# Turning gathered rows with DMA moves and 32x32 VectorE turns in place of TensorE transposes

## The chip, the cores and the metric

The kernel runs on one core of a Trainium2 chip. The metric is the device time of one execution in microseconds. Before the change three executions took 1135.97, 1136.03 and 1137.70 us; the median is 1136.03. The core has five engines that work side by side, each through its own list in order: TensorE (PE, matmuls and transposes into PSUM), VectorE (DVE), ScalarE (ACT), GpSimd (POOL, here the issuer of indirect DMAs) and SyncE (SP, here the issuer of plain DMAs). 16 DMA engines move the data. Engines meet at semaphores.

## The reference

x is 4 x 512 tokens of 512 features. After a layer norm the result is x plus two branches: a decaying scan over the tokens between two 512x512 projections, and a mixture of experts:

```python
scores = jax.nn.softmax(x2d @ wg_router.T, axis=-1)
topk_w, topk_idx = jax.lax.top_k(scores, TOP_K)             # 6 of 32 experts per token
...
g = jnp.einsum('ecd,edf->ecf', xe, w_gate)                  # xe: the rows routed to each expert
u = jnp.einsum('ecd,edf->ecf', xe, w_up)                    # d = 512, f = 352
ye = jnp.einsum('ecf,efd->ecd', jax.nn.silu(g) * u, w_down)
y = jnp.sum(y_tok.reshape(T, TOP_K, D) * topk_w[..., None], axis=1)
sh = jax.nn.silu(x2d @ ws_gate) * (x2d @ ws_up) @ ws_down   # two shared halves for all tokens
return y + sh
```

All of it is float32. The kernel gets that precision from reduced-precision products: it splits each operand into a high and a low part and multiplies three times (hi·hi, lo·hi, hi·lo).

## The kernel before, in words

The work after the scan branch goes in 40 units u: eight units for the shared halves (units 0 to 7: four groups of 512 tokens, two halves of the width each) and 32 routed units (8 to 39), one per expert, in the order of the experts' load. The routed experts of ranks 0 to 15 have four blocks of up to 128 gathered rows (448 down to 392 rows in all), those of ranks 16 to 31 three blocks (384 down to 360). That makes 16 x 4 + 16 x 3 = 112 blocks.

TensorE's list in unit u is gate_up(u, 0), down(u-1, 2), gate_up(u, 1), down(u, 0), gate_up(u, 2), down(u, 1): the 352 inner columns are worked in three chunks. Matmuls contract over the partitions, so the gathered rows, which lie one row per partition, must first stand with features on the partitions. For that x_T(nxt, t) (L1037) stands four times between those parts: block t of the next unit, four transposes of 128x128 into the PSUM tile p_tx, with feature 4p + c on partition p in chunk c. ScalarE copies p_tx to xT_hi (xt_hi, L727), VectorE subtracts to get xT_lo (xt_lo, L1471). One p_tx serves all blocks, so x_T waits for the xT_lo of the block before.

GpSimd gathers (gather, L511): for each block one indirect DMA fetches rows of xn_rows from HBM into xe, which has two halves of four blocks, for even and odd units. It gathers for u + 2 once the blocks of unit u are turned (s_tx), then it scatter-adds the output rows of u - 1 into out.

SyncE loads an expert's weights (rank_set, L377): gate, up and two pieces of down, into one of two raw buffers, as soon as ScalarE and VectorE have split what the buffer held (s_w). This falls into the unit three before the one that uses the weights; ScalarE's w_hi and VectorE's w_lo of them are made in the unit before it. The new code below is ordered by the same means: each engine's list is written out by hand in these loops, and semaphores do the rest.

VectorE's list in a routed unit: mult(3u) (first product of silu(gate) and up), xT_lo, w_lo of gate, output rows, hT_lo of the first chunk, more xT_lo and w_lo, mult(3u+1), w_lo of down, xT_lo, hT_lo of the second chunk (which down(u, 1) waits for), xT_lo, and then the last chunk.

Of the kernel before, what the change touches and what calls it, by code (L numbers as in the profile page):

```python
# [14 lines left out]
P = 128  # L15
# [4 lines left out]
DC = D // P  # L20
# [32 lines left out]

HALF = P // 2
MAINB = HEAVY * NB_BIG + (E - HEAVY) * NB_SMALL
XMAX = 64
# [16 lines left out]
def blocks(u):  # L73
    return TPB if u < SH else NB_BIG if rank_of(u) < HEAVY else NB_SMALL
# [6 lines left out]
def blocks_before(u):  # L81

    return sum(blocks(i) for i in range(SH, u))


# [27 lines left out]
def build(nc, x, w_in, w_out, decay, bias, wg, w_gate, w_up, w_down, ws_gate, ws_up, ws_down, out,  # L113
          xn_rows, table):
    with ExitStack() as ctx:
# [6 lines left out]
        def sem(name):  # L122
            return ctx.enter_context(nc.semaphore(name))
# [13 lines left out]
        xT_hi = [at(f"xT_hi{i}", [P, DC, S], F32R, 2 * RAW + 2 * i * XT) for i in range(2)]  # L137
        xT_lo = [at(f"xT_lo{i}", [P, DC, S], F32R, 2 * RAW + (2 * i + 1) * XT) for i in range(2)]
        first4 = at("first4", [P, 4, D], F32, 2 * RAW)
        scan = at("scan", [P, DC, S], F32, 2 * RAW + 2 * XT)  # L140
# [50 lines left out]

        xe = xnT[:, 0:2].rearrange("p b c s -> p (b c) s")
        y_sb = [rows[:, i, :] for i in range(4)]
# [74 lines left out]
        s_gi = sem("extra_index_staged")  # L268
        s_gat = [[sem(f"gathered{i}_{t}") for t in range(4)] for i in range(2)]
        s_scat = sem("scattered")  # L270
        s_turn = sem("pool_turn")
# [71 lines left out]
        def _(sp):  # L343
# [108 lines left out]
        def _(pool):  # L452
# [58 lines left out]
            def gather(u):  # L511
                for t in range(blocks(u)):
                    n, col = block_rows(u, t), column(u, t)
# [21 lines left out]
            for i in range(4):  # L535
                pool.wait_ge(s_xns[i], 16 * TILES // 4)
            pool.wait_ge(s_xt, 2)
            gather(SH)
            gather(SH + 1)
            for u in range(SH, UNITS):  # L540
                if u + 2 < UNITS:
                    pool.wait_ge(s_tx, blocks_before(u + 1))
                    gather(u + 2)
                if u == SH + 1:
                    for i in range(4):
                        pool.wait_ge(s_sst[i], 16 * TPB)
                if u > SH:
                    scatter(u - 1)
# [8 lines left out]
            with pool.If(more > 0):  # L557
                with pool.Fori(0, more) as k:
# [4 lines left out]
                    wait(s_gi, 3 * k + 3)  # L563
                    wait(s_tx, k + XB_ALL)
                    pool.indirect_dma_start(
                        out=xe[:, 0, :], out_offset=None, in_=xn_rows[:, :],
                        in_offset=bass.IndirectOffsetOnAxis(ap=gidx[:], axis=0),
                        bounds_check=ROWS - 1).then_inc(s_gat[0][0], 16)
                    wait(s_ya, k + 2 * E + 1)
# [7 lines left out]
        def _(act):  # L577
# [149 lines left out]
            def xt_hi(u, t):  # L727
                i = blocks_before(u) + t
                n = block_rows(u, t)
                act.wait_ge(s_tx, i + 1)  # L730
                copy(xT_hi[u % 2][:, :, t * P:t * P + n],
                     p_tx[:].rearrange("p (c t) -> p c t", c=DC)[:, :, 0:n]).then_inc(s_xth, 1)

# [63 lines left out]
            with act.If(more > 0):  # L797
                with act.Fori(0, more) as k:
# [3 lines left out]
                    for j in range(SPLITS):  # L802
                        copy(split_part(w_hi, 0, j), raw_part(0, j)).then_inc(s_wh, 1)
                    act.wait_ge(s_tx, k + XB_ALL + 1)
                    copy(xT_hi[0][:, :, 0:P], p_tx[:].rearrange("p (c t) -> p c t", c=DC)
# [23 lines left out]
        def _(pe):  # L829
# [206 lines left out]

            def x_T(u, t):  # L1037
                i = blocks_before(u) + t
                pe.wait_ge(s_gat[u % 2][t], 16 * (rank_of(u) // 2 + 1))
                if i == 0:  # L1040
                    pe.wait_ge(s_tab, 5)
                else:
                    pe.wait_ge(s_xt, B + i)
                for c in range(DC):
                    last = t_.transpose(p_tx[:, c * P:(c + 1) * P], xe[:, 4 * (u % 2) + t, c::DC],  # L1045
                                        ident[:])
                last.then_inc(s_tx, 1)

            def table_T():
# [8 lines left out]
            for u in range(UNITS):  # L1058
                nxt = u + 1 if SH <= u + 1 < UNITS else None
                gate_up(u, 0)  # L1060
                if u == 0:
                    out_proj(3)
                if nxt is not None:
                    x_T(nxt, 0)
                if u > 0:
                    down(u - 1, 2)
                if nxt is not None:
                    x_T(nxt, 1)
                gate_up(u, 1)
                if nxt is not None:  # L1070
                    x_T(nxt, 2)
                down(u, 0)
                if nxt is not None and blocks(nxt) > 3:
                    x_T(nxt, 3)
                gate_up(u, 2)
                if u == SH - 2:
                    table_T()
                down(u, 1)
# [4 lines left out]
            with pe.If(more > 0):  # L1083
                with pe.Fori(0, more) as k:
                    pe.wait_ge(s_gat[0][0], 16 * k + 16 * (E // 2 + 1))
                    pe.wait_ge(s_xt, k + B + XB_ALL)
# [36 lines left out]
        def _(dve):  # L1123
# [345 lines left out]
            dve.wait_ge(s_biasl, 16)  # L1469

            def xt_lo(u, t):  # L1471
                i = blocks_before(u) + t
                n = block_rows(u, t)
                dve.wait_ge(s_xth, B + i + 1)
                low(xT_lo[u % 2][:, :, t * P:t * P + n],
                    p_tx[:].rearrange("p (c t) -> p c t", c=DC)[:, :, 0:n],
                    xT_hi[u % 2][:, :, t * P:t * P + n]).then_inc(s_xt, 1)

# [48 lines left out]
            for u in range(UNITS):  # L1527
# [7 lines left out]
                if nxt is not None:  # L1535
                    xt_lo(nxt, 0)
                if split is not None:
                    w_lo_piece(split, GATE)
                if u > SH:
                    y_out(u - 1, 1)  # L1540
                if u > 0:
                    h_lo(3 * u)
                if u > SH and blocks(u - 1) > 3:
                    y_out(u - 1, 3)
# [11 lines left out]
                if u < SH - 2 and u % 2 == 0:  # L1556
                    xg_lo(u // 2 + 1)
                mult(3 * u + 1)
                if split is not None:
                    w_lo_piece(split, DOWN)  # L1560
                if nxt is not None:
                    xt_lo(nxt, 2)
                h_lo(3 * u + 1)
                if nxt is not None and blocks(nxt) > 3:
# [72 lines left out]
```

## Time and profile before

| | |
|---|---|
| median of three executions | 1136.03 us |
| the profiled execution's own time | 1135.81 us |
| its span in the trace | 1134.0 us |
| TensorE busy | 1014.0 us, 89% of the span |
| VectorE, ScalarE, GpSimd busy | 609.3, 472.9, 442.3 us (54%, 42%, 39%) |
| transposes of gathered rows (L1045) | 448 matmuls, from 424.7 to 1088.6 us |
| DMA | 155.37 MB, 65,800 packets |

Busy time is a mean over very different stages. Up to about 310 us come the norm, the scan branch, the routing and a stretch in which TensorE gets its instructions slowly; up to 424 us the shared units; from there to 1116 us the routed units, and at the end the last scatters. A row of the timeline gives start, duration, engine, line, operation with output and input, shape and count, and in brackets the idle time before it with what ended it. A matmul's duration reaches into the next one, so the pace of TensorE is read from the starts.

### The profile page before, as it was taken

Reading aid. Unit: us, or ns where it says so; the run is one execution under the profiler, and the core shown is the slowest. Engines: PE = TensorE matmul, PEld = TensorE weight load, DVE = VectorE, ACT = ScalarE, POOL = GpSimd, SP = SyncE. Lnnn points to the kernel's source line nnn. Section 1 sums busy time; section 2 is a strip of 40 time slices with the busy share of each in tenths; the row PEclk is TensorE's granted clock in tenths of the full one; section 3 lists DMA queues with packets and bytes.
Section 4 is the critical chain, followed back from the end, with each engine's and each line's share of the span. In section 5 each row is a group of like instructions: output and inputs, shape, how many; then the busy total and the mean of one; then the engine's idle time right before and its main releaser. Section 6 shows DMA issues by size and latency. Waiting matters only on the chain.

```text
span 1134.0 us, 14305 instructions
## 1 busy us (share of the span) xinstructions
PE 1014.0 (89%) x5043; PEld 902.6 (80%) x5044; DVE 609.3 (54%) x1009; ACT 472.9 (42%) x810; POOL 442.3 (39%) x350
## 2 busy tenths in 40 slices
PE   5999897622399999999999999999999999999993
PEld 5997786411188878889999999999999999999992
DVE  5778789100043335665566556655646565565651
ACT  4533331000022224554565456545656464555541
POOL 3000007777400013255455545543644444354522
PEclk9899898755599999999999999999999999999997
DMA  7406161000042022677667766775775867676623
GB/s 277 150 24 222 54 212 55 1 1 1 7 151 75 1 92 79 231 171 204 172 140 169 207 165 145 175 210 142 162 235 147 236 157 208 178 198 191 156 29 51
DMA packets 65800, 155.37 MB, mean 137 GB/s; under 512 B 10916, under 2 KB 12964, under 8 KB 65728
## 3 DMA queue, kind: packets, MB, share of 16 engines
q0 software_dynamic: 26704, 54.35, 24.7%
q1 hardware_dynamic: 37632, 97.66, 24.7%
q10 hardware_dynamic: 1392, 2.43, 0.6%
q8 instruction: 41, 0.67, 0.3%
q14 instruction: 31, 0.25, 0.1%
HBM read 113.56 MB, written 40.85 MB: 136 GB/s over the span
## 4 chain that ended last, share of the span: by engine, by line
PE 80%; DVE 8%; issue 8%; DMA 2%; ACT 1%; POOL 0%; DVEq 0%; POOLq 0%; ACTq 0%
PE p_gu L865 14%; PE p_gu L866 13%; PE p_gu L867 13%; PE p_y L865 9%; PE p_y L866 8%; PE p_y L867 8%; PE p_tx L1045 5%; PE p_gu L945 3%; PE p_gu L943 3%; DVE w_lo L1133 2%; DMA raw<-L_attn_W_in 1%; PE p_y L851 1%; PE p_y L1011 1%; PE p_y L1009 1%; DVE scan L1379 1%
## 5 line engine op out<-in xcount | busy, mean ns | idle before, releaser
L528 POOL DMA_INDIRECT out<-rows,ids x112 | 213.7, 1908 | 299.8 <-ACT rows L588 247.2
L865 PE MATMUL p_gu<-xT_hi,w_hi 128*128 128x512 f32 (+12 forms) x800 | 287.3, 359 | 13.4 <-issue 13.3
L866 PE MATMUL p_gu<-xT_lo,w_hi 128*128 128x512 f32 (+12 forms) x800 | 283.2, 354 | 17.4 <-issue 17.4
L867 PE MATMUL p_gu<-xT_hi,w_lo 128*128 128x512 f32 (+12 forms) x800 | 283.5, 354 | 14.1 <-issue 14.0
L514 POOL DMA_INDIRECT xnT<-xn_rows,ids x112 | 118.5, 1058 | 187.7 <-DVE wts L1518 118.1
L865 PE MATMUL p_y<-w_hi,hT_hi 128*128 128x512 f32 (+1 forms) x384 | 158.5, 413 | 17.4 <-issue 8.9
L866 PEld LDWEIGHTS p_gu<-xT_lo,w_hi 128*128 128x128 f32 x800 | 151.7, 190 | 27.4 <-issue 18.7
L502 POOL DMA_INDIRECT slot_table<-pay,slot_i x96 | 99.4, 1036 | 189.0 <-DVE slot_i L1303 160.1
L865 PEld LDWEIGHTS p_gu<-xT_hi,w_hi 128*128 128x128 f32 x800 | 152.2, 190 | 26.1 <-issue 17.2
L867 PEld LDWEIGHTS p_gu<-xT_hi,w_lo 128*128 128x128 f32 x800 | 151.5, 189 | 26.5 <-issue 19.6
L632 ACT ACTIVATE sg<-p_gu 128x512 f32<-128x512 f32 (+24 forms) x120 | 62.1, 517 | 258.4 <-PE p_gu L867 181.7
L1325 DVE TENSOR_TENSOR h_sb<-sg,p_gu 128x512 f32<-128x512 f32 (+12 forms) x80 | 47.1, 589 | 226.4 <-PE p_gu L867 131.5
L1133 DVE TENSOR_TENSOR w_lo<-raw,w_hi 128x1024 fp32r<-128x1024 f32 (+2 forms) x136 | 163.3, 1222 | 5.2 <-ACT w_hi L588 4.1
L866 PE MATMUL p_y<-w_lo,hT_hi 128*128 128x512 f32 (+1 forms) x384 | 152.6, 398 | 8.9 <-issue 8.9
L867 PE MATMUL p_y<-w_hi,hT_lo 128*128 128x512 f32 (+1 forms) x384 | 152.6, 397 | 8.9 <-issue 8.9
L588 ACT ACTIVATE w_hi<-raw 128x1024 fp32r<-128x1024 f32 (+2 forms) x136 | 140.0, 1058 | 9.4 <-PE p_y L867 9.4
L588 ACT ACTIVATE hT_hi<-h_sb 128x384 fp32r<-128x384 f32 (+9 forms) x120 | 64.7, 539 | 94.1 <-DVE h_sb L1325 58.8
L865 PEld LDWEIGHTS p_y<-w_hi,hT_hi 128*128 128x128 f32 (+1 forms) x384 | 74.3, 194 | 31.9 <-issue 10.1
L588 ACT ACTIVATE xT_hi<-p_tx 128x512 fp32r<-128x512 f32 (+3 forms) x112 | 61.1, 546 | 87.2 <-PE p_tx L1045 87.0
L867 PEld LDWEIGHTS p_y<-w_hi,hT_lo 128*128 128x128 f32 (+1 forms) x384 | 73.4, 191 | 26.1 <-issue 10.1
L866 PEld LDWEIGHTS p_y<-w_lo,hT_hi 128*128 128x128 f32 (+1 forms) x384 | 73.8, 192 | 22.3 <-issue 10.1
L1133 DVE TENSOR_TENSOR hT_lo<-h_sb,hT_hi 128x384 fp32r<-128x384 f32 (+9 forms) x120 | 68.9, 574 | 31.3 <-ACT hT_hi L588 30.7
(178 smaller groups left out, 1267.5 us busy)
## 6 DMA issues: line engine op xcount, KB each, us to landing
raw<-L_ffn_w_gate SPq DMA_DIRECT2D x32, 704.0 KB
raw<-L_ffn_w_up SPq DMA_DIRECT2D x32, 704.0 KB
raw<-L_ffn_w_down SPq DMA_DIRECT2D x32, 512.0 KB
out<-rows SPq DMA_DIRECT2D x28, 256.0 KB, 2.8
xring<-L_attn_x SPq DMA_DIRECT2D x24, 256.0 KB, 4.2
raw<-L_ffn_w_down SPq DMA_DIRECT2D x32, 192.0 KB
xn_rows<-rows SPq DMA_DIRECT2D x16, 256.0 KB, 4.2
xring<-out SPq DMA_DIRECT2D x16, 256.0 KB, 3.9
```

Source lines behind the costliest of these rows:

```text
L502: pool.indirect_dma_start(out=table[:, :], in_=pay[:, c, :], in_offset=None, out_offset=bass.IndirectOffsetOnAxis(ap=slot_i[:, c:c + 1], a ...
L514: pool.indirect_dma_start(out=xe[0:n, 4 * (u % 2) + t, :], out_offset=None, in_=xn_rows[:, :], in_offset=bass.IndirectOffsetOnAxis(ap=ids[ ...
L528: pool.indirect_dma_start(out=out[:, :], in_=y_sb[t][0:n, :], in_offset=None, out_offset=bass.IndirectOffsetOnAxis(ap=ids[0:n, col:col + 1 ...
L588: return a.activation(dst, src, ACT.Copy, scale=scale)
L632: a.activation(sg[0:k, 0:n], p_gu[2 * q % 3][0:k, 0:n], ACT.Silu).then_inc(s_sg, 1)
L865: t_.matmul(dst, stat[0], mov[0], start=first, stop=False)
L866: t_.matmul(dst, stat[0], mov[1], start=False, stop=False)
L867: return t_.matmul(dst, stat[1], mov[0], start=False, stop=last)
L943: t_.matmul(dst[:, 0:n], w_nar[:, s, kc, :], x[0][:, kc, 0:n], start=(kc == 0), stop=False)
L1045: last = t_.transpose(p_tx[:, c * P:(c + 1) * P], xe[:, 4 * (u % 2) + t, c::DC], ident[:])
L1133: return v.tensor_tensor(dst, src, hi, ALU.subtract)
L1325: v.tensor_tensor(h_sb[0:k, 0:n], sg[0:k, 0:n], p_gu[(2 * q + 1) % 3][0:k, 0:n], ALU.mult).then_inc(s_h, 1)
```

## The change

x_T is taken out of TensorE's list. In its place:

- SyncE, in quarters(u), waits for all gathers of unit u and then issues 16 DMAs inside SBUF. The DMA (a_, b) takes from the rows b·32 to b·32+31 of every block the features a_·128 to a_·128+127 and puts them on partitions a_·32 to a_·32+31 of a second buffer xq, as piece b. One piece is 128 floats (512 bytes).
- VectorE, in squares(u, t), turns 32x32 squares from xq to xT_raw: partition a_·32+j, features in four strides, becomes partition a_·32+i with feature 4(a_·32+i) + s in chunk s. So features are on the partitions as before. xT_raw lies where xT_lo lies and is overwritten by it.
- xt_hi and xt_lo read xT_raw instead of p_tx. ScalarE waits for the square turns (s_sq).
- GpSimd's gather waits for xT_lo (s_xt) instead of the transposes, and gathers whole multiples of 32 rows. xe moves to the other half of xnT, its old place holds xq; the first gather thus waits for all four groups of shared tokens (s_xt at 4).

```diff
@@ tensors
-        xe = xnT[:, 0:2].rearrange("p b c s -> p (b c) s")
+        xe = xnT[:, 2:4].rearrange("p b c s -> p (b c) s")
+        xq = [xnT[:, i].rearrange("p t (b d) -> p t b d", d=P) for i in range(2)]
@@ SyncE
+            def quarters(u):
+                par, last = u % 2, blocks(u) - 1
+                for t in range(blocks(u)):
+                    sp.wait_ge(s_gat[par][t], 16 * (rank_of(u) // 2 + 1))
+                for a_ in range(QUARTERS):
+                    for b in range(QUARTERS):
+                        n = blocks(u) if b * SQ < block_rows(u, last) else last
+                        sp.dma_start(xq[par][a_ * SQ:(a_ + 1) * SQ, 0:n, b, :],
+                                     xe[b * SQ:(b + 1) * SQ, 4 * par:4 * par + n, a_ * P:(a_ + 1) * P]
+                                     ).then_inc(s_xq[par], 16)
             for t in range(TPB, TILES):
+                if t == TILES - TPB:
+                    quarters(SH)
+                    quarters(SH + 1)
                 store_shared(t)
...
             for r in range(2, E):
+                quarters(SH + r)
                 rank_set(r, SPLITS * r)
@@ GpSimd
-            pool.wait_ge(s_xt, 2)
+            pool.wait_ge(s_xt, B)
...
-                    pool.wait_ge(s_tx, blocks_before(u + 1))
+                    pool.wait_ge(s_xt, B + blocks_before(u + 1))
                     gather(u + 2)
@@ ScalarE, xt_hi
-                act.wait_ge(s_tx, i + 1)
+                act.wait_ge(s_sq, i + 1)
@@ TensorE: x_T and its four calls in the unit loop are gone
@@ VectorE
+            def squares(u, t):
+                n = gather_rows(u, t)
+                if t == 0:
+                    dve.wait_ge(s_ud, 3 * (u - 1))
+                    dve.wait_ge(s_xq[u % 2], 16 * QUARTERS * QUARTERS * (rank_of(u) // 2 + 1))
+                v.transpose(
+                    xT_raw[u % 2][:, :, t * P:t * P + n].rearrange("p s (b j) -> p b s j", j=SQ),
+                    xq[u % 2][:, t, 0:n // SQ, :].rearrange("p b (i s) -> p b s i", s=DC)
+                ).then_inc(s_sq, 1)
```

VectorE's list, from the first product of the routed unit with 432 rows on (its first hT_lo part is of 384 columns). Before:

```order
L1325 TENSOR_TENSOR h_sb<-sg,p_gu 128x432
L1133 TENSOR_TENSOR xT_lo_55<-p_tx,xT_hi_53 128x4x128
L1133 TENSOR_TENSOR w_lo<-raw,w_hi 128x1024
L1492 TENSOR_SCALAR rows<-p_y,wts 128x512
L1133 TENSOR_TENSOR hT_lo<-h_sb,hT_hi 128x384
L1133 TENSOR_TENSOR hT_end<-h_sb,hT_end 128x48
L1488 SCALAR_TENSOR_TENSOR rows<-p_y,wts,rows 56x512
L1133 TENSOR_TENSOR xT_lo_55<-p_tx,xT_hi_53 128x4x128
```

The same stretch of VectorE's list now:

```order
L1334 TENSOR_TENSOR h_sb<-sg,p_gu 128x432
L1486 STREAM_TRANSPOSE xT_raw_57<-xnT 128x4x4x32
L1142 TENSOR_TENSOR w_lo<-raw,w_hi 128x1024
L1142 TENSOR_TENSOR xT_lo_55<-xT_raw_57,xT_hi_53 128x4x128
L1512 TENSOR_SCALAR rows<-p_y,wts 128x512
L1142 TENSOR_TENSOR hT_lo<-h_sb,hT_hi 128x384
L1142 TENSOR_TENSOR hT_end<-h_sb,hT_end 128x48
L1486 STREAM_TRANSPOSE xT_raw_57<-xnT 128x4x4x32
L1508 SCALAR_TENSOR_TENSOR rows<-p_y,wts,rows 56x512
L1142 TENSOR_TENSOR xT_lo_55<-xT_raw_57,xT_hi_53 128x4x128
```

The STREAM_TRANSPOSE rows are the square turns; xq is shown as xnT, in which it lies. The first turn stands right behind the first product, and w_lo of gate has changed places with the first xT_lo.

SyncE's list between two weight loads of routed experts. Before, one load follows the other (TENSOR_LOAD reads the expert's number):

```order
L378 TENSOR_LOAD rank_eid
L378 ISA x2
L355 ISA
L355 DMA raw<-L_ffn_w_gate 128x1408
L355 DMA raw<-L_ffn_w_up 128x1408
L361 DMA raw<-L_ffn_w_down 128x2x512
L363 ISA
L363 DMA raw<-L_ffn_w_down 96x512
L378 TENSOR_LOAD rank_eid
```

Now, with the last and the first of the quarters around one load:

```order
L458 DMA xnT<-xnT 32x4x128 x2
L458 DMA xnT<-xnT 32x3x128 x2
L392 TENSOR_LOAD rank_eid
L392 ISA x2
L369 ISA
L369 DMA raw<-L_ffn_w_gate 128x1408
L369 DMA raw<-L_ffn_w_up 128x1408
L375 DMA raw<-L_ffn_w_down 128x2x512
L377 ISA
L377 DMA raw<-L_ffn_w_down 96x512
L458 DMA xnT<-xnT 32x4x128 x2
L458 DMA xnT<-xnT 32x3x128 x2
```

Each load of weights is now behind the 16 quarters of the same expert and so behind the wait for its gathers.

## Rows read from the trace of the kernel before

**Rows 1.** The page, part 4: shares of the chain that ended last, by engine.

```profile
PE 80%; DVE 8%; issue 8%; DMA 2%; ACT 1%; POOL 0%; DVEq 0%; POOLq 0%; ACTq 0%
```

**Rows 2.** Busy time by stretch: PE, PEld, DVE, ACT, POOL, PEclk, DMA share, GB/s.

```profile
562.00:584.60 22.60, 22.52 (x119) 20.79 (x118) 13.29 (x22) 12.27 (x24) 11.77 (x8) 1.00 0.66 160
885.10:904.60 19.50, 19.50 (x108) 18.35 (x107) 11.76 (x18) 10.76 (x18) 8.94 (x6) 1.00 0.71 193
```

**Rows 3.** Timeline, TensorE, one big unit: start, duration, engine, line, operation.

```profile
561.94 0.35 PE L865 MATMUL p_gu<-xT_hi,w_hi 128*128 128x416 f32 x1
...
577.18 0.39 PE L1011 MATMUL p_y<-w_lo,hT_end 128*128 128x512 f32 x1
577.65 0.72 PE L1045 MATMUL p_tx<-ident,xnT 128*128 128x128 f32 x4
...
578.40 0.35 PE L866 MATMUL p_gu<-xT_lo,w_hi 128*128 128x416 f32 x1
...
581.98 0.40 PE L865 MATMUL p_y<-w_hi,hT_hi 128*128 128x512 f32 x1
...
584.51 0.35 PE L865 MATMUL p_gu<-xT_hi,w_hi 128*128 128x416 f32 x1
```

**Rows 4.** Timeline, TensorE, one small unit.

```profile
885.14 0.33 PE L865 MATMUL p_gu<-xT_hi,w_hi 128*128 128x384 f32 x1
...
889.33 0.63 PE L1045 MATMUL p_tx<-ident,xnT 128*128 128x128 f32 x4
...
890.03 0.39 PE L866 MATMUL p_y<-w_lo,hT_hi 96*128 96x512 f32 x1
...
902.58 0.39 PE L865 MATMUL p_y<-w_hi,hT_hi 128*128 128x512 f32 x1
```

**Rows 5.** Timeline, VectorE, the same big unit.

```profile
566.68 0.59 DVE L1325 TENSOR_TENSOR h_sb<-sg,p_gu 128x416 f32<-128x416 f32 x1 [3.43 <-PE p_gu L867]
...
577.89 0.18 DVE L1133 TENSOR_TENSOR hT_end<-h_sb,hT_end 128x32 fp32r<-128x32 f32 x1
```

**Rows 6.** Timeline, VectorE, the same small unit.

```profile
890.63 0.69 DVE L1133 TENSOR_TENSOR xT_lo<-p_tx,xT_hi 128x512 fp32r<-128x512 f32 x1 [0.49 <-ACT xT_hi L588]
...
896.80 0.55 DVE L1325 TENSOR_TENSOR h_sb<-sg,p_gu 128x384 f32<-128x384 f32 x1 [0.40 <-issue]
...
899.54 0.55 DVE L1133 TENSOR_TENSOR hT_lo<-h_sb,hT_hi 128x384 fp32r<-128x384 f32 x1
```

**Rows 7.** Instructions on the tile p_tx: duration ns min/median/max, first and last start.

```profile
L1145 DVE COPY xnT<-p_tx x8: 682/684/692, 10.7 to 69.2; 128x512 f32<-128x512 f32 x8
```

**Rows 8.** The same view for line 1379, the scan.

```profile
L1379 DVE TENSOR_TENSOR_SCAN scan<-dec,q_sb x16: 1190/1224/1228, 31.4 to 130.3; 128x512 f32<-128x512 f32 x16
```

**Rows 9.** Timeline, GpSimd: a gather behind another.

```profile
580.62 1.04 POOL L514 DMA_INDIRECT xnT<-xn_rows,ids  x1 [0.31 <-issue]
```

**Rows 10.** The tile xnT: all gathers.

```profile
DMA to landing us min/median/max: 3.0/6.1/8.6
```

**Rows 11.** Timeline, SyncE: four stores, then a weight load.

```profile
454.68 2.12 SPq L426 DMA_DIRECT2D out<-rows  x4
457.81 0.36 SPq L355 DMA_DIRECT2D raw<-L_ffn_w_gate  x1
```

**Rows 12.** Timeline, ScalarE: w_hi of gate in the next small unit.

```profile
907.35 1.05 ACT L588 ACTIVATE w_hi<-raw 128x1024 fp32r<-128x1024 f32 x1
```

**Rows 13.** Timeline, unit 7: the last gather for unit 8, and down(7, 0).

```profile
425.12 1.38 POOL L514 DMA_INDIRECT xnT<-xn_rows,ids  x1 [0.30 <-issue]
...
434.63 0.48 PE L865 MATMUL p_y<-w_hi,hT_hi 128*128 128x512 f32 x1
```

**Rows 14.** The page, part 6: output, input, queue, count, KB each, us to landing.

```profile
out<-rows SPq DMA_DIRECT2D x28, 256.0 KB, 2.8
```

**Rows 15.** DMA queue from 200 to 220 us, writes of 8 bytes: packets, MB, share.

```profile
q0 software_dynamic: 480, 0.02, 2.0%
```

**Rows 16.** DMA queue from 456 to 468 us: weights and stores.

```profile
q1 hardware_dynamic: 1379, 4.17, 97.0%
```

More of the change, by code:

```diff
@@ L54 @@
 HALF = P // 2
+SQ = 32
+QUARTERS = P // SQ
 MAINB = HEAVY * NB_BIG + (E - HEAVY) * NB_SMALL
@@ L83, in blocks_before, with gather_rows @@
     return sum(blocks(i) for i in range(SH, u))
+def gather_rows(u, t):
+    return -(-block_rows(u, t) // SQ) * SQ
 def ends_half(u):
@@ L138, in build @@
         xT_lo = [at(f"xT_lo{i}", [P, DC, S], F32R, 2 * RAW + (2 * i + 1) * XT) for i in range(2)]
+        xT_raw = [at(f"xT_raw{i}", [P, DC, S], F32, 2 * RAW + (2 * i + 1) * XT) for i in range(2)]
         first4 = at("first4", [P, 4, D], F32, 2 * RAW)
@@ L269, in build @@
         s_gat = [[sem(f"gathered{i}_{t}") for t in range(4)] for i in range(2)]
+        s_xq = [sem(f"quarters_loaded{i}") for i in range(2)]
+        s_sq = sem("squares_turned")
+        s_xg = sem("extra_gathered")
         s_scat = sem("scattered")
@@ L512, in gather @@
                 for t in range(blocks(u)):
-                    n, col = block_rows(u, t), column(u, t)
+                    n, col = gather_rows(u, t), column(u, t)
                     pool.indirect_dma_start(
@@ L563, in _ @@
                     wait(s_gi, 3 * k + 3)
-                    wait(s_tx, k + XB_ALL)
+                    wait(s_xt, k + B + XB_ALL)
                     pool.indirect_dma_start(
@@ L729, in xt_hi @@
                 n = block_rows(u, t)
-                act.wait_ge(s_tx, i + 1)
+                act.wait_ge(s_sq, i + 1)
                 copy(xT_hi[u % 2][:, :, t * P:t * P + n],
-                     p_tx[:].rearrange("p (c t) -> p c t", c=DC)[:, :, 0:n]).then_inc(s_xth, 1)
+                     xT_raw[u % 2][:, :, t * P:t * P + n]).then_inc(s_xth, 1)
             def y_out(u, t):
@@ L1035, in y_free @@
                     pe.wait_ge(s_yv, dve_y(u - 1, t))
[L1037 to L1047, printed above, removed]
             def table_T():
@@ L1058, in _ @@
             for u in range(UNITS):
-                nxt = u + 1 if SH <= u + 1 < UNITS else None
                 gate_up(u, 0)
@@ L1084, in _ @@
                 with pe.Fori(0, more) as k:
[L1085 removed]
+                    pe.wait_ge(s_xg, 16 * k + 16)
                     pe.wait_ge(s_xt, k + B + XB_ALL)
@@ L1473, in xt_lo @@
                 n = block_rows(u, t)
+                at_ = slice(t * P, t * P + n)
                 dve.wait_ge(s_xth, B + i + 1)
-                low(xT_lo[u % 2][:, :, t * P:t * P + n],
-                    p_tx[:].rearrange("p (c t) -> p c t", c=DC)[:, :, 0:n],
-                    xT_hi[u % 2][:, :, t * P:t * P + n]).then_inc(s_xt, 1)
+                low(xT_lo[u % 2][:, :, at_], xT_raw[u % 2][:, :, at_], xT_hi[u % 2][:, :, at_]
+                    ).then_inc(s_xt, 1)
             def y_out(u, t):
@@ L1535, in _ @@
                 if nxt is not None:
-                    xt_lo(nxt, 0)
+                    squares(nxt, 0)
                 if split is not None:
                     w_lo_piece(split, GATE)
+                if nxt is not None:
+                    xt_lo(nxt, 0)
                 if u > SH:
@@ L1542, in _ @@
                     h_lo(3 * u)
+                if nxt is not None:
+                    squares(nxt, 1)
                 if u > SH and blocks(u - 1) > 3:
@@ L1557, in _ @@
                     xg_lo(u // 2 + 1)
+                if nxt is not None:
+                    squares(nxt, 2)
                 mult(3 * u + 1)
@@ L1562, in _ @@
                     xt_lo(nxt, 2)
+                if nxt is not None and blocks(nxt) > 3:
+                    squares(nxt, 3)
                 h_lo(3 * u + 1)
```

12 lines of the change are left out of this document (2 added, 10 removed).

## The prediction

> **What bounds the kernel now.** I read the chain of waits first: 80% of the time to the end is TensorE's, and no other engine has a tenth [rows 1]. Then the busy time by stretch, for one expert of four blocks and one of three (below: a big and a small unit; 16 of each): TensorE is busy 22.5 of 22.6 us and 19.5 of 19.5, at a granted clock of 1.00 (its 2.4 GHz level), while VectorE has 13.3 and 11.8 and the 16 DMA engines are busy 0.66 and 0.71 of the time [rows 2]. So from about 425 us on TensorE alone sets the pace, and what leaves its queue is gained until something else is late. Two things have little room: VectorE, which works in order and gets the new turns, and the DMA engines, which get the move of the quarters. For both I walked one unit through the timeline.
>
> **What TensorE loses.** A group of four transposes stands between two runs of matmuls. In the small unit the group starts at 889.33 and the second matmul behind it at 890.03, 0.70 later, where one matmul step is 0.23 (eleven of them from 581.98 to 584.51): a group costs 0.47 [rows 3, 4]. The big unit's fourth group also waits: from 577.18 to 578.40 are 1.22 us, of which 0.23 and 0.19 would be there without it, so 0.80 [rows 3]. A big unit loses 3 x 0.47 + 0.80 = 2.2 of 22.57 (561.94 to 584.51) and becomes 20.4; a small one loses 1.4 of 19.5 and becomes 18.1. 16 x 2.2 + 16 x 1.4 = 58 us. Matmuls on both sides stand back to back, so nothing hides these groups and nothing of them can stay.
>
> **What VectorE gets.** The square turns: three of 128x512 per unit, and in big units a fourth of a short block (32 or 64 rows). The trace has no such operation. A copy of 128x512 took 0.68 [rows 7], a subtraction of 384 columns 0.55 [rows 6]; the slowest row of 128x512 is the scan, 1.22 [rows 8]. Ends: 0.55 and 1.22; I take 0.65, nearest to the copy. xT_hi and xT_lo now read SBUF and not PSUM: per column 0.55 for 384 is what 0.68 for 512 is, so nothing, 0.1 each way. The end that matters is hT_lo of the second chunk, which down(u, 1) waits for. Big unit: from 4.7 us into the unit (566.68) VectorE works almost without a gap to 577.89 + 0.18, 16.1 into it [rows 5]. Three turns and a short one add 2.25, but 0.45 of it fills the gap in which the first xT_lo waits for ScalarE (0.49 in the small unit): 17.9. TensorE comes to down(u, 1) at 20.0 today and at 17.8 afterwards. Small unit: end at 900.09, 15.0 into it; plus 1.95, less the gap of 0.49 and 0.4 that the second product now does not wait for TensorE [rows 6]: 16.0, and TensorE is there at 17.4 - 1.4 = 16.0 [rows 4]. In both the cover is used up to the last tenths; at 1.22 a turn each unit would lose 1.6.
>
> **What the queues get.** SP issues 16 DMAs per unit, each 32 partitions x up to 4 blocks x 512 B = 64 KB, after the unit's gathers have landed, and only behind them the weights of the same expert, which today go out as soon as the weight buffer is split. Queued behind the wait on SP are those four weight DMAs and the next unit's quarters; for the weights ScalarE waits, for the quarters VectorE. The path through a small unit, counted from its start: last xT_lo at about 15.2 lets POOL gather; three gathers at 1.35 apart [rows 9] and a landing of 6.1 [rows 10]: 24.0. 16 issues at 0.53 (four stores took 2.12) and 1.0 before the next weight issue [rows 11]: 33.5. The gate weights, 0.72 MB at 358 GB/s (4.17 MB in 12 us at 97% busy) [rows 16] plus a store's landing of 2.8 [rows 14]: 38.3. ScalarE wants them 2.7 into a unit [rows 12], that is two units on at 2 x 18.1 + 2.7 = 38.9. In a big unit the same sum gives 42.7 against 43.5. The quarters themselves are wanted later than they land by 5 us and more. So this loop over two units is about as long as TensorE's work; each us it grows costs half a us per unit. I take 6 us in all for the two tight chains (0.2 per unit), from 0 to 32.
>
> The DMA engines: a big unit's 2,048 pieces of 512 B. No row has an SBUF-to-SBUF move. Pieces of 8 B took 13 ns (480 in 2.0% of 16 x 20 us) [rows 15], packets of 3.0 KB 135 ns (1,379 in 97% of 16 x 12 us) [rows 16]: ends 13 and 135. I take 13 + 512 B at 22.4 GB/s = 36 ns, as the first is nearly all fixed cost and the second nearly all bytes. 2,048 x 36 / 16 = 4.6 us; 0.66 to 0.70 of 22.6 is 15.5; sum 20.1 of 20.4. Small: 3.5 + 13.8 = 17.3 of 18.1. They just fit. The Trainium skill (DMA: Bandwidth & Descriptors, Why small descriptors are slow) holds that moves inside SBUF do not pay the penalty of small pieces, and gives 32 B a cycle and 3 cycles more per piece: by its figures an estimate of 22 ns, 2.9 us a unit; no row here shows it.
>
> **What the first routed unit pays.** Today its blocks are turned one by one as they land. Afterwards VectorE stops at the first turn of unit 8, in unit 7, until all four blocks are gathered and all 16 DMAs have landed, and behind it stand w_lo, xT_lo and the hT_lo that down(7, 0) needs. The last gather is issued at 425.12 [rows 13]; it lands at 431.2 by the median of 6.1; 8.5 for SP and 2.8 landing: 442.5; turn, w_lo, xT_lo and hT_lo about 3.2: 445.7. TensorE reaches down(7, 0) at 434.63 today [rows 13], 1.4 earlier afterwards: 12.5 us of standing still. With gathers landing in 3.0 it is 9.4. I take 11.
>
> **Sum.** 1135.8 (this execution's own time, 0.2 under the median of 1136.0; its span is 1134.0) - 58 + 11 + 6 = 1095. The gathers' rounding to 32 rows and POOL's wait for xT_lo in place of the transposes are in the path above and cost nothing else.
>
> **Rivals.**
> (a) The loop through gathers, quarters and weights is late. For it: quarters and the scatter-adds run at the same time, and the sums above leave 0.6 to 0.8. Against: 0.36 per issue, as the weight load has [rows 11], in place of 0.53 gives 2.7 back. At 2 us over, 26 us more: 1121.
> (b) Slower: the DMA engines become the bound. For it: they have 0.3 of the time free, and each of these DMAs reads and writes only 32 of the 128 partitions. Against: SP spreads them over 7 us. It decides from where saving and loss meet: 16 x (22.6 - 15.5 - 0.128 q) + 16 x (19.5 - 13.8 - 0.096 q) = 11 gives q = 54 ns per piece. At 65 ns units become 23.8 and 20.0: 1136 + 19 + 8 + 11 = 1174; at 135 far more.
> (c) A turn takes 1.22: 32 x 1.6 = 51 us back: 1146, slower too.
> (d) DMAs this small do not overlap. Four stores issued 0.53 apart land 2 to 3 us after their own issue, so they do [rows 11, 14]; one after the other, 16 x 2.8 = 45 us would be the unit, some 1900 in all. The Trainium skill's rule stands beside it: coalesce many small transfers, under 64 KB one pays mostly overhead (same page, Rules for kernel authors); the trace speaks against it as a bound on the rate, not as a delay.
> (e) The change gives nothing: would need the transposes hidden today; rows 3 and 4 show none that is. Only a balance of (a) and the start would end there: about 1136.
>
> **Chances.** Forecast (1078 to 1108) 0.50; (a) 0.18; (e) 0.04; (b) 0.15; (c) 0.08; (d) 0.02; slower in some other way 0.03. Faster by over 0.2% (2.3 us, about what a measurement of this kernel can tell) 0.68, within 0.04, slower 0.28. The range, 1076 to 1165, takes in (a), (c) and the near part of (b); above it stand the far part of (b), (d), below it hardly anything.
>
> **What would show it.** Right: unit periods near 20.4 and 18.1, no p_tx group from 425 on, turns of 0.65, one TensorE gap of about 10 us between 430 and 447, DMA share 0.9 or more. (a) shows as w_hi waiting for a DMA, (b) as a DMA share of 1.0 with turns or scatters waiting, (c) as down(u, 1) waiting for hT_lo. The forecast is wrong if TensorE idles more than 1 us in an average unit.

## The result and the profile after

The changed kernel takes 1158.02 us, the median of 10 runs (1150.03 to 1168.14), beside 1135.19 us for the kernel before (10 runs): 1.0194 times the time before, 95% interval 1.0168 to 1.0219. It is slower; the forecast was 1095 us and faster. The time lies near the upper end of the range. The profiled execution took 1152.61 us, span 1150.9.

The chain that ended last, by engine (the page, part 4), answers to [rows 1]:

```profile
PE 33%; DVE 28%; issue 13%; DMA 10%; SPq 8%; ACT 5%; POOL 2%; ACTq 0%; DVEq 0%; POOLq 0%
```

TensorE had 80% of it; now VectorE, the DMAs and SP's queue (SPq) have almost half. TensorE did get shorter, 968.3 us busy where it had 1014.0, and it waits instead. From the view of waits (waiting instruction, what it waited for, us in total, times, the longest), TensorE's largest wait for another engine, one of ScalarE, and one more of TensorE. PEld is TensorE's weight load; it waits beside PE, so the first two rows overlap and don't add up:

```profile
PEld p_y L895 <- DVE hT_lo L1142: 83.8, 38, 12.2
...
PE p_y L895 <- DVE hT_lo L1142: 52.0, 20, 11.7
ACT w_hi L618 <- DMA raw<-L_ffn_w_gate: 47.0, 23, 3.7
...
PE p_y L895 <- DVE hT_end L1142: 19.5, 16, 2.3
```

Two things are late: hT_lo, which VectorE writes and down(u, 1) reads (in big units TensorE waits for its last columns, hT_end), and the gate weights. The price of a turn stands in the view of the tile xT_raw (duration ns min/median/max):

```profile
L1486 DVE STREAM_TRANSPOSE xT_raw<-xnT x112: 392/1084/1104, 438.0 to 1104.6; 128x512 f32<-128x512 f32 x96, 128x128 f32<-128x128 f32 x11, 128x256 f32<-128x256 f32 x5
```

A turn of 128x512 takes 1.08 us, not 0.65. VectorE in a small unit, from the first product to the second hT_lo (timeline; the bracket is idle time before the row and what ended it). Before, the same row of work began here and ended with the last row of [rows 6], at 900.09:

```profile
889.59 0.56 DVE L1325 TENSOR_TENSOR h_sb<-sg,p_gu 128x384 f32<-128x384 f32 x1 [2.97 <-PE p_gu L867]
```

Now:

```profile
931.35 0.55 DVE L1334 TENSOR_TENSOR h_sb<-sg,p_gu 128x384 f32<-128x384 f32 x1 [3.14 <-PE p_gu L897]
931.82 1.07 DVE L1486 STREAM_TRANSPOSE xT_raw<-xnT 128x512 f32<-128x512 f32 x1
...
935.64 1.08 DVE L1486 STREAM_TRANSPOSE xT_raw<-xnT 128x512 f32<-128x512 f32 x1
937.43 0.69 DVE L1142 TENSOR_TENSOR xT_lo<-xT_raw,xT_hi 128x512 fp32r<-128x512 f32 x1 [0.70 <-ACT xT_hi L618]
...
940.46 1.10 DVE L1486 STREAM_TRANSPOSE xT_raw<-xnT 128x512 f32<-128x512 f32 x1
...
944.14 0.56 DVE L1142 TENSOR_TENSOR hT_lo<-h_sb,hT_hi 128x384 fp32r<-128x384 f32 x1
```

This row of work takes 944.70 - 931.35 = 13.35 us, where it took 10.50, with gaps of 1 us in all, while VectorE stood idle for 3.14 us just ahead of its first product. TensorE's side of it, down(u, 1) of this unit and of the next:

```profile
944.75 0.50 PE L895 MATMUL p_y<-w_hi,hT_hi 128*128 128x512 f32 x1 [1.70 <-DVE hT_lo L1142]
...
965.74 0.80 PE L895 MATMUL p_y<-w_hi,hT_hi 128*128 128x512 f32 x1 [2.75 <-DVE hT_lo L1142]
```

The second is the later one because its weights came late. SP issues the quarters and only then the weights (a row of sixteen DMAs, then one), and ScalarE waits for these:

```profile
934.71 11.59 SPq L458 DMA_DIRECT2D xnT<-xnT  x16
947.33 0.12 SPq L369 DMA_DIRECT2D raw<-L_ffn_w_gate  x1
```

```profile
952.69 1.06 ACT L618 ACTIVATE w_hi<-raw 128x1024 fp32r<-128x1024 f32 x1 [3.00 <-DMA raw<-L_ffn_w_gate]
```

VectorE's w_lo then waits for w_hi, and its row of work becomes 1.0 us longer, 14.35 us from 951.34 on:

```profile
953.79 1.23 DVE L1142 TENSOR_TENSOR w_lo<-raw,w_hi 128x1024 fp32r<-128x1024 f32 x1 [0.90 <-ACT w_hi L618]
```

Sixteen issues take 11.59 us, 0.72 each (10.8 in the unit after), where 0.53 was taken from [rows 11]. Units are uneven for it: mostly 20.0 to 21.6 us in the small ones, 21.4 and a few times 22.8 in the big ones (from one third product on VectorE to the next). The two stretches, by the columns of [rows 2], and then 2 us each around the longer gap:

```profile
931.35:951.34 19.99, 18.29 (x97) 16.83 (x96) 14.61 (x21) 9.78 (x17) 9.02 (x6) 1.00 0.80 201
951.34:973.76 22.42, 19.67 (x97) 17.85 (x96) 14.67 (x21) 11.72 (x19) 8.67 (x6) 0.92 0.86 245
...
964.00:966.00 2.00, 0.26 (x1) 0.26 (x2) 1.90 (x4) 0.22 (x1) 0.00 (x0) 0.87 0.84 183
966.00:968.00 2.00, 2.00 (x5) 1.56 (x6) 1.39 (x3) 0.77 (x2) 1.64 (x2) 0.50 0.42 69
968.00:970.00 2.00, 2.00 (x9) 1.68 (x8) 0.58 (x2) 0.52 (x1) 1.70 (x2) 0.78 0.83 244
```

A gap is paid twice: behind the 2.75 us the granted clock is 0.50 (the 1.2 GHz level) for a stretch, and 97 matmul rows take 19.67 us of TensorE's time and not 18.29. Behind the gap of 1.70 it stayed at 1.00.

The start, VectorE's first turn and down(7, 0) on TensorE:

```profile
438.02 1.08 DVE L1486 STREAM_TRANSPOSE xT_raw<-xnT 128x512 f32<-128x512 f32 x1 [13.31 <-DMA xnT<-xnT]
```

```profile
441.47 0.79 PE L895 MATMUL p_y<-w_hi,hT_hi 128*128 128x512 f32 x1 [11.74 <-DVE hT_lo L1142]
```

### The profile page after: what moved, and what is told of

Read it like the earlier page. It is cut to its first block, busy times and chain, and to the rows that moved or that the text cites. A ratio compares the mean times of both kernels' runs of the same rounds, so it can differ in the third digit from the quotient of the medians.

```text
span 1150.9 us, 14001 instructions
## 1 busy us (share of the span) xinstructions
PE 968.3 (84%) x4595; PEld 851.2 (74%) x4596; DVE 706.0 (61%) x1121; ACT 478.0 (42%) x810; POOL 425.9 (37%) x350
## 3 DMA queue, kind: packets, MB, share of 16 engines
q1 hardware_dynamic: 97664, 124.24, 33.6%
## 4 chain that ended last, share of the span: by engine, by line
PE 33%; DVE 28%; issue 13%; DMA 10%; SPq 8%; ACT 5%; POOL 2%; ACTq 0%; DVEq 0%; POOLq 0%
DVE w_lo L1142 9%; SPq L458 8%; PE p_gu L895 6%; PE p_gu L897 6%; PE p_gu L896 6%; DVE xT_raw L1486 5%; DMA xnT<-xn_rows,ids 5%; PE p_y L895 5%; PE p_y L896 4%; PE p_y L897 4%; DMA raw<-L_ffn_w_gate 4%; DVE xT_lo L1142 3%; ACT w_hi L618 3%; DVE hT_lo L1142 2%; POOL xnT L544 1%
## 5 line engine op out<-in xcount | busy, mean ns | idle before, releaser
L895 PE MATMUL p_gu<-xT_hi,w_hi 128*128 128x512 f32 (+12 forms) x800 | 284.2, 355 | 15.2 <-issue 15.1
L558 POOL DMA_INDIRECT out<-rows,ids x112 | 193.1, 1724 | 247.3 <-DVE rows L1512 154.8
L544 POOL DMA_INDIRECT xnT<-xn_rows,ids x112 | 122.8, 1097 | 276.5 <-DVE xT_lo L1142 132.4
L895 PEld LDWEIGHTS p_gu<-xT_hi,w_hi 128*128 128x128 f32 x800 | 152.4, 191 | 31.3 <-issue 20.4
L1142 DVE TENSOR_TENSOR w_lo<-raw,w_hi 128x1024 fp32r<-128x1024 f32 (+2 forms) x136 | 162.3, 1215 | 15.8 <-ACT w_hi L618 13.8
L662 ACT ACTIVATE sg<-p_gu 128x512 f32<-128x512 f32 (+24 forms) x120 | 60.9, 508 | 186.7 <-PE p_gu L897 90.0
L618 ACT ACTIVATE xT_hi<-xT_raw 128x512 fp32r<-128x512 f32 (+3 forms) x112 | 65.0, 580 | 142.8 <-DVE xT_raw L1486 135.2
L1486 DVE STREAM_TRANSPOSE xT_raw<-xnT 128x512 f32<-128x512 f32 x112 | 112.0, 1000 | 13.3 <-DMA xnT<-xnT 13.3
L618 ACT ACTIVATE hT_hi<-h_sb 128x384 fp32r<-128x384 f32 (+9 forms) x120 | 64.2, 535 | 92.0 <-DVE h_sb L1334 56.6
```

The lines of the kernel that those rows point to most:

```text
L544: pool.indirect_dma_start(out=xe[0:n, 4 * (u % 2) + t, :], out_offset=None, in_=xn_rows[:, :], in_offset=bass.IndirectOffsetOnAxis(ap=ids[ ...
L558: pool.indirect_dma_start(out=out[:, :], in_=y_sb[t][0:n, :], in_offset=None, out_offset=bass.IndirectOffsetOnAxis(ap=ids[0:n, col:col + 1 ...
L618: return a.activation(dst, src, ACT.Copy, scale=scale)
L662: a.activation(sg[0:k, 0:n], p_gu[2 * q % 3][0:k, 0:n], ACT.Silu).then_inc(s_sg, 1)
L895: t_.matmul(dst, stat[0], mov[0], start=first, stop=False)
L1142: return v.tensor_tensor(dst, src, hi, ALU.subtract)
```

## The experiments

Theory A: the loss is VectorE's row up to hT_lo, too long because a turn costs 1.08 us, plus weights that stand behind the quarters in a row of waits, plus the start. Rival B: it is the quarters' traffic. Rival C: VectorE alone. Unit lengths below are from one third product on VectorE to the next, in the profiled execution.

### A square of four: turns, quarters, both, neither

Turns without quarters:

```diff
-                quarters(SH + r)
                 rank_set(r, SPLITS * r)
...
-                    xq[u % 2][:, t, 0:n // SQ, :].rearrange("p b (i s) -> p b s i", s=DC)
+                    xe[:, 4 * (u % 2) + t, :].rearrange("p (b d) -> p b d", d=P)[:, 0:n // SQ, :]
+                    .rearrange("p b (i s) -> p b s i", s=DC)
```

> The 512 DMAs of quarters are left out and the turns read the gathered rows themselves, so the features on a partition are not the reference's; the turns, ACT's roundings and the order on VectorE stay as in the changed kernel. Theory A (VectorE's row from mult(3u) to the second hT_lo of a unit is longer than TensorE's, because a turn takes 1.08 us and not 0.65; and the weights come late in every other unit because they stand behind the quarters on SP): the late weights and the start's stop go, the wait of TensorE for hT_lo stays at 1.5 to 1.9 us in every small unit, all units run at the pace of the quicker ones (20.3 big, 20.0 small): 1110 to 1125 us. Rival B (the quarters' traffic on the DMA engines is the whole loss): the time falls to what TensorE alone gives, 1135 - 58 = 1077 to 1090 us, and the wait for hT_lo goes with it. Rival C (VectorE is the whole loss, the DMAs cost nothing): it stays at 1150 to 1160 us.

1133.18 us (10 runs), ratio 0.9958 (0.9933 to 0.9982). Most units are steady at 21.4 and 20.0. A had the 20.0, but put the big units at 20.3, and the time is 8 us over its range; 16 big units of 1.1 us more would make 18. TensorE's down(u, 1) of a small unit still waits, with no quarters in the kernel:

```profile
914.52 0.50 PE L891 MATMUL p_y<-w_hi,hT_hi 128*128 128x512 f32 x1 [1.73 <-DVE hT_lo L1138]
```

Quarters without turns (squares(), and its four calls, go; xq_f is the tile of the quarters, as it lies):

```diff
-                act.wait_ge(s_sq, i + 1)
+                if t == 0:
+                    act.wait_ge(s_ud, 3 * (u - 1))
+                    act.wait_ge(s_xq[u % 2], 16 * QUARTERS * QUARTERS * (rank_of(u) // 2 + 1))
...
-                     xT_raw[u % 2][:, :, t * P:t * P + n]).then_inc(s_xth, 1)
+                     xq_f(u, t)).then_inc(s_xth, 1)
```

> The turns on VectorE are left out; ACT and VectorE round and split the quarters as they lie, so the result is not the reference's. The quarters, their place on SP and all waits for them stay. Theory A: VectorE's row is 3.25 us (small) or 4.3 us (big) shorter, TensorE no longer waits for hT_lo except where the weights are late; what stays is the late weights and the start's 10 to 15 us: 1105 to 1130 us. Rival B (traffic): 1145 to 1158 us. Rival C (VectorE alone): 1077 to 1095 us, the forecast's size.

1116.19 us, ratio 0.9813 (0.9767 to 0.9859), inside A's range. Units alternate, 20.0 and 18.2 in the middle of the small ones, and the gate weights are late in every second:

```profile
895.01 1.06 ACT L622 ACTIVATE w_hi<-raw 128x1024 fp32r<-128x1024 f32 x1 [4.88 <-DMA raw<-L_ffn_w_gate]
933.34 1.06 ACT L622 ACTIVATE w_hi<-raw 128x1024 fp32r<-128x1024 f32 x1 [5.24 <-DMA raw<-L_ffn_w_gate]
```

Neither (the edits of both, with ScalarE waiting for the gathers):

> Neither quarters nor turns: ACT and VectorE round and split the gathered rows as they lie, so the result is not the reference's; TensorE's transposes are gone as in the changed kernel. This is what the removal on TensorE alone is worth, and with the kernels without quarters (1133 us), without turns (1116 us) and with both (1158 us) it makes a square of four. Theory A (the forecast's first term, 58 us, was right, and the turns and the quarters each cost on their own): 1075 to 1085 us, big units at 20.3 us, small ones at 18.1; the turns then cost about 55 us alone, the quarters about 40 us. Rival (TensorE's part was overrated, the weights or the gathers set a floor near the kernel without turns): 1100 to 1116 us, so that the quarters cost nothing by themselves.

1075.48 us, ratio 0.946 (0.9444 to 0.9476); units 20.2 and 18.1. So from 1075.5 the turns alone cost 57.7 us, the quarters alone 40.7, both 82.5: 16 less than the sum, as would be where what is late for one reason hides some of what is late for the other. C is out, since quarters cost by themselves. Ahead of unit 7, where the kernels do the same work, the profiled executions already differ by up to 12 us. Without that stretch, from the third product of unit 6 to that of unit 39, the four take 635.2 (neither), 694.4 (turns), 674.7 (quarters) and 715.2 us (both), which gives nearly the same costs: 59.2, 39.5 and 80.0.

### The price of the turn

The turn reads 32 neighbours, in the changed kernel and in the one without quarters:

```diff
-                    xq[u % 2][:, t, 0:n // SQ, :].rearrange("p b (i s) -> p b s i", s=DC)
+                    xq[u % 2][:, t, 0:n // SQ, :].rearrange("p b (s i) -> p b s i", s=DC)
```

> The changed kernel with each turn reading its 512 features a partition side by side and not every fourth one (32 neighbouring elements in place of 32 at a stride of 4 elements); the order of features is then not the reference's. If the stride makes the turn slow (theory S), a turn of 128x512 takes 0.5 to 0.7 us and the time falls by about 15 to 30 us; if a turn of 32-bit values takes 1.8 ns an element in any order (theory R), it stays at 1.05 to 1.10 us and the time at 1150 to 1165 us.

```profile
L1486 DVE STREAM_TRANSPOSE xT_raw<-xnT x112: 302/704/712, 441.8 to 1099.7; 128x512 f32<-128x512 f32 x96, 128x128 f32<-128x128 f32 x11, 128x256 f32<-128x256 f32 x5
```

The stride costs 0.38 of the 1.08 us: theory S. The one run took 1146.98 us, 11 us under the changed kernel and less than the 15 to 30 that S expected; the weights are late there too, w_hi waits 68.2 us for those of gate in all. Without quarters:

> The kernel without quarters whose turns read the gathered rows themselves, with the reads of a turn side by side as in the run of the plain turn (0.70 us a turn of 128x512 in place of 1.08); features and their order are not the reference's. Nothing but the price of the turn differs from the kernel of 1133 us, and no weights are late in it. Theory A (TensorE's wait for the second hT_lo is the excess of VectorE's row, so each unit is shorter by what three turns save, 3 x 0.38 = 1.1 us, until TensorE's own 20.3 and 18.1 us are reached): big units 20.3 to 20.5 us, small ones 18.8 to 19.1, in all 1092 to 1104 us; the forecast's 0.65 us a turn would then have cost about what the forecast said, had it been the price. Rival (it is the number of steps handed back and forth between VectorE and ACT, not the turn's duration): 1120 to 1133 us.

1085.13 us, ratio 0.9567 (0.9527 to 0.9608, to the kernel of 1133, measured again beside it at 1132.5): 48 us under that kernel, 7 under A's range, more than its three times 0.38 a unit (36), and within 10 us of the kernel with neither. Units 20.2 and 18.9; the wait in a small unit is shorter by 1.16, what three turns save:

```profile
916.72 0.50 PE L891 MATMUL p_y<-w_hi,hT_hi 128*128 128x512 f32 x1 [0.57 <-DVE hT_lo L1138]
```

The hand-overs between VectorE and ScalarE are the same in both kernels, so it is the duration that counts. In the two profiled executions 6.8 us of the difference lie ahead of unit 7, where both do the same work, and 44.0 in units 7 to 39: 4.2 in 7 and 8 (47.4 us in place of 51.6), 1.2 each in 9 to 23 and 1.4 each from 24 on, where the kernel of 1133 has two late units of 21.3. A's 1.1 a unit is thus the main part; why the rest goes with it stays open.

### The row of waits on SP and POOL

Weights ahead of the quarters of the same unit:

```diff
-                quarters(SH + r)
                 rank_set(r, SPLITS * r)
+                quarters(SH + r)
```

> SP issues the weights of a unit ahead of its quarters; all else as in the changed kernel. Theory A (late weights come from standing behind 10 to 11.6 us of quarters on SP): the wait of w_hi for the gate weights, 47 us in 23 places, falls under 10 us, units no longer alternate, and the time is 1120 to 1140 us, about 30 us under the changed kernel; the wait for hT_lo in small units stays. Rival B (the DMA engines' traffic delays the weights wherever they stand): the transfers of the weights merely overlap the quarters, under 10 us gained, 1148 to 1158 us. Rival C (VectorE alone): no gain, 1152 to 1160 us.

1150.4 us, ratio 1.0123 (1.0075 to 1.0172). The wait for gate weights is gone and most units are steady at 21.4 and 20.0, the pace of turns alone. But only 8 us came of it, where A expected about 30; the time lies in the range of B, whose reason A's steady units speak against. The late units fall back on VectorE's row, which is nearly as late (13.35 us of work, 14.35 with the late weights), and the start stays: units 7 and 8 take 62.3 us here, 51.6 with turns alone.

The kernel before, with the quarters issued and unread:

```diff
...
+                quarters(SH + r)
                 rank_set(r, SPLITS * r)
...
```

> The kernel before with its transposes on TensorE, and with the 512 DMAs of quarters issued on SP at the changed kernel's places, whose result nobody reads. Theory A: the weights are late again behind the quarters, so the loop over two units is near or over TensorE's period, above all in the small units (19.5 us): 1140 to 1165 us, and the wait of w_hi for gate weights comes back at 20 to 60 us in sum. Rival B (traffic): 1165 us or more, with the gathers and the stores slower too. Rival C (VectorE alone): 1133 to 1140 us, as before.

1142.69 us, ratio 1.0043 (1.001 to 1.0076): the lower end of A, and against B, whose traffic is all here. w_hi waits 18.4 us in sum, a little under A's 20 to 60. TensorE with its transposes, at 19.5 us in a small unit, seems slow enough to cover most of the lateness.

The gather waits for the quarters of two units before, not for VectorE's splits:

```diff
-                    pool.wait_ge(s_xt, B + blocks_before(u + 1))
+                    pool.wait_ge(s_xq[u % 2], 16 * QUARTERS * QUARTERS * (rank_of(u) // 2 + 1))
                     gather(u + 2)
...
+                if u > SH + 1:
+                    sp.wait_ge(s_sq, blocks_before(u - 1))
```

> The changed kernel with one wait moved: POOL's gather of a unit's rows waits until the quarters of two units before have landed, not until VectorE has split all blocks of two units before; SP's quarters wait for VectorE's turns of two units before instead. Theory A (the weights come late because quarters, then weights, wait in one row for a gather that itself waits for the end of VectorE's work, a loop over two units): the gate weights' wait of 47 us falls under 15, units stop alternating, pace 21.4 and 20.0 us as in the kernels without quarters: 1135 to 1147 us. Rival (16 issues of 0.65 us on SP are too long wherever they stand): the wait stays over 35 us and the time at 1150 to 1160 us.

1152.05 us, ratio 1.0125 (1.01 to 1.0149). The wait fell from 47.0 to 22.3 us, not under 15, and the time missed A's range by 5. This alone settles little.

### Moving the turns

On top of the early gather, two turns go into VectorE's idle time at the end of the unit before:

```diff
-                if nxt is not None:
+                if nxt == SH:
                     squares(nxt, 0)
...
                 h_lo(3 * u + 2)
+                if SH < u + 2 < UNITS:
+                    for t in range(2):
+                        squares(u + 2, t)
```

> The kernel with the early gather, and two of a unit's turns moved on VectorE from between mult(3u) and the second hT_lo to the end of the unit before, where VectorE idles 3.1 to 3.6 us for TensorE's gate and up products. Theory A (TensorE waits in each unit for hT_lo because VectorE's row up to it is 1.7 us longer than TensorE's, while VectorE has idle time elsewhere): the waits for hT_lo nearly go, pace 20.3 to 20.6 in big units and 18.1 to 18.5 in small ones, 1088 to 1105 us, faster than the kernel before. Rival (VectorE's whole work per unit or the transfers set the pace, the place of the turn does not matter): 1130 to 1147 us, like the kernel with the early gather alone.

1112.22 us, ratio 0.9768 (0.9741 to 0.9795): 40 us for a change of place, with the same turns and the same transfers. It is over A's range by 7: every second unit is long again, as gate weights now wait 66.2 us in sum. Then POOL issues gather(u + 3) where it issued gather(u + 2), ahead of scatter(u - 1):

```diff
-                if u + 2 < UNITS:
-                    pool.wait_ge(s_xq[u % 2], 16 * QUARTERS * QUARTERS * (rank_of(u) // 2 + 1))
-                    gather(u + 2)
+                for v in ([u + 2] if u == SH else []) + [u + 3]:
+                    if v < UNITS:
+                        pool.wait_ge(s_xq[v % 2], 16 * QUARTERS * QUARTERS * (rank_of(v) // 2))
+                        gather(v)
```

> The kernel with early turns, and POOL issues the gather of a unit ahead of the scatter that stood before it in its row, one scatter earlier. In the kernel with early turns every second unit is still 1 to 3 us long because the quarters wait for a gather issued behind three scatters (it lands 9 us after its issue), and the weights wait behind the quarters. Theory A (what is left is that row of waits, not the amount of traffic): quarters and weights come in time, units run at 20.3 (big) and 18.1 to 18.3 us (small), and with the start's 11 us still paid the time is 1086 to 1097 us. Rival B (the quarters' traffic itself slows gathers and weights): units keep alternating, 1105 to 1114 us.

1090.38 us, ratio 0.9587 (0.9549 to 0.9624), as A said. Units are 20.2 and 18.1, those of the kernel with neither: units 9 to 39 take 588.8 us in both. Over 80 us of small units (columns as [rows 2]):

```profile
880.00:960.00 80.00, 80.00 (x424) 75.00 (x423) 65.86 (x92) 49.05 (x82) 42.13 (x28) 1.00 0.98 254
```

TensorE is busy 80.00 of 80.00 us with all turns and all quarters beside it, at a DMA share of 0.98. B is out.

The start: the first routed unit's turns and splits behind the last shared unit's second hT_lo (on ScalarE likewise):

```diff
                 h_lo(3 * u + 1)
...
+                if nxt == SH:
+                    for t in range(blocks(nxt)):
+                        squares(nxt, t)
+                    for t in range(blocks(nxt)):
+                        xt_lo(nxt, t)
```

> As the kernel with the gather ahead, and the first routed unit's turns and splits stand behind the second hT_lo of the last shared unit, not ahead of its first one, so that VectorE and ACT do the last shared unit's work while the first quarters are moved. Theory A (11.5 us of the change's loss is the start, where VectorE waits 13 us for the first quarters with the shared unit's hT_lo behind it): 6 to 10 us under the kernel with the gather ahead, 1077 to 1090 us. Rival (TensorE then waits as long at the first routed unit's gate and up products): no difference, 1086 to 1097 us.

1082.47 us, ratio 0.9525 (0.9489 to 0.9562): 7.9 us less, inside A's range. This version beats both kernels. Of the start's 11.74 us this stays, now at gate and up of unit 8:

```profile
446.43 0.74 PE L899 MATMUL p_gu<-xT_hi,w_hi 128*128 128x448 f32 x1 [3.96 <-DVE xT_lo L1146]
```

The same edit alone, on the changed kernel:

> The changed kernel with nothing but the order of the first routed unit's turns and splits changed as above. Theory A (the start's stop adds to the loss by itself): 6 to 10 us under the changed kernel, 1147 to 1152 us. Rival (the start is caught up later, since VectorE's row and the weights set the pace of the units): 1155 to 1160 us.

1155.31 us, ratio 1.0147 (1.0111 to 1.0183), 2.7 us under the changed kernel with overlapping intervals: not told apart from nothing, and in the rival's range. The third product of unit 7 does come 7.7 us sooner after the first gather (27.7, not 35.4), and in the profiled execution units 9 to 39 take 6.5 us more (659.6, not 653.1): it was lost again there, where other waits set the pace, as the rival had it.

## Why the prediction was wrong, step by step

Over units 7 to 39 of the profiled executions (third products, as above) the kernel before takes 696.0 us, the one with neither 635.2, the changed one 715.2. The forecast's three terms are then -58 forecast and -60.9 measured for TensorE, 11 and 15.8 for the start (units 7 and 8, changed kernel against the one with neither), 6 and 64.2 for the two tight chains (units 9 to 39).

- **TensorE loses 58 us**: right. 1135.2 - 1075.5 = 59.7; units of 20.2 and 18.1 where 20.4 and 18.1 were forecast.
- **VectorE's turns**: the step that failed, by its size. A turn was bounded by 0.55 and 1.22 and put at 0.65 "nearest to the copy"; it took 1.08. The row's end and TensorE's arrival were put 0.1 us apart or less, so all of the difference became waiting. The term, 6 us for the tight chains together, measured 57.7 for the turns alone. At 0.70 a turn it measured 10, so most of the loss is the price. The walk through the unit was sound in big units (20.2 at 0.70, the pace with neither) and half a microsecond short in small ones. By its own steps (the row before, three turns, less the two gaps of 0.49 and 0.40 that it took off) the row of work there is 10.50 + 2.10 - 0.89 = 11.71 us at 0.70 a turn; it took 916.67 - 904.49 = 12.18, as behind the second turn VectorE waits 0.70 for ScalarE's xT_hi, a wait that the walk did not have:

```profile
904.49 0.55 DVE L1330 TENSOR_TENSOR h_sb<-sg,p_gu 128x376 f32<-128x376 f32 x1 [3.09 <-PE p_gu L893]
...
909.81 0.69 DVE L1138 TENSOR_TENSOR xT_lo<-xT_raw,xT_hi 128x512 fp32r<-128x512 f32 x1 [0.70 <-ACT xT_hi L614]
...
916.12 0.55 DVE L1138 TENSOR_TENSOR hT_lo<-h_sb,hT_hi 128x376 fp32r<-128x376 f32 x1
```

  Rival (c), 1.6 us a unit and 51 us in all, was this case; it had 0.08. For an operation that no row showed, with a walk that left no cover, the upper end deserved far more than that. The copy it was likened to reads its 512 columns in order; the turn reads every fourth. The Trainium skill has a rule for this that the forecast passed over (Advanced Engine Details and Errata, SBUF Cachelines): SBUF has lines of 16 bytes, and reads that go to another line each time are slower. Every fourth 32-bit value is another line each time, and the runs agree: 1.08 us so, 0.70 in order. That the lines are the reason was not tested by another stride.
- **The loop through gathers, quarters and weights**: failed too. It was put at 38.3 us against 38.9. An issue took 0.64 to 0.72 and not 0.53, and quarters alone cost 40.7 us with the start in them. Counted from the first gather, unit 7's third product comes 13.0 us later without turns than with neither (33.8 and 20.8), which leaves 27.7 for the loop; rival (a) said 26. Both terms stood at the edge of their cover and were costed together at 6 of a possible 32.
- **The start**: right in place and nearly in size. 11 us forecast, a gap of 11.74 measured, at the place named; units 7 and 8 take 15.8 us more than with neither. What its removal gives back hangs on the rest: 7.9 us where the units run at TensorE's pace, 2.7, not told from nothing, in the changed kernel.
- **The DMA engines**: right that they just fit, and 36 ns a piece lies within what the runs give. Of the changed kernel, then of the one with turns only, the page's packets and the rows of the hardware queue:

```profile
DMA packets 125835, 182.60 MB, mean 159 GB/s; under 512 B 19012, under 2 KB 72900, under 8 KB 125760
q1 hardware_dynamic: 97664, 124.24, 33.6%
```

```profile
DMA packets 65798, 155.98 MB, mean 137 GB/s; under 512 B 10820, under 2 KB 12868, under 8 KB 65728
q1 hardware_dynamic: 37632, 97.66, 24.7%
```

  The queue differs by 60,032 packets, of which 8,192 are under 512 B, 16 for each of the 512 DMAs; the other 51,840 are the pieces. (33.6% of 16 x 1150.9 - 24.7% of 16 x 1137.6 us) / 51,840 = 33 ns a piece, where 36 was forecast. The same sum gives 36 for the kernel before with and without quarters (34.7% of 16 x 1140.5, 24.7% of 16 x 1134.0 us), 37 for the two without turns (36.3% of 16 x 1115.7, 26.3% of 16 x 1083.0), and 44 for the kernel with the gather ahead against the one with neither (39.1% of 16 x 1089.3). The Trainium skill's 22 ns by estimate (DMA: Bandwidth & Descriptors, Why small descriptors are slow) lies under all four. Rival (b), which needed 54, fell; with a share of 0.98 TensorE did not wait. Rival (d) was argued from stores of 256 KB, at least four times a quarter's size; it fell by units of 18.1 us with sixteen quarters in each.
- **The clock**: not in the sum. The wait of 2.75 us cost a stretch at 0.50 behind it (19.67 us of matmuls in place of 18.29), which no term held.
- **Slower, not faster**: 59.7 saved and 82.5 paid, by the square: 1135.2 - 59.7 + 82.5 = 1158. That the time came out inside the stated range, 1076 to 1165, is no merit of the sum: the range reached up to rival (c), which had 0.08.

## What to carry to other kernels

When work moves off the engine that sets the pace, walk the engine that gets it up to the result the first one waits for, and if the two ends meet within tenths, the price of the unseen operation decides: give its upper bound the weight. Then look for idle time on the receiving engine in the same unit: here moving two turns behind the unit's last result, and one gather ahead of a scatter, turned 2% slower into 4% faster with the same operations. Where several waits overlap, mending one shows little until the next is mended too.

## What the hardware showed unexpectedly

A turn in 32x32 squares of 32-bit values takes 0.70 us for 128x512 and 0.30 for 128x128 when it reads neighbours, 1.09 and 0.40 when it reads every fourth element (means of the changed kernel): 1.04 and 1.79 ns a column between the two sizes. A DMA of 64 KB or 48 KB inside SBUF takes SP 0.64 to 0.72 us to issue, in rows of sixteen, where four stores to memory took 0.53 each [rows 11]. And a DMA share of 0.98 can go with a TensorE that never waits: the share alone doesn't show a bound (in the changed kernel, from 962 to 964 us, the view even gives 1.10).
